# Layer 0's one-hots, made one tile at a time with a per-partition scalar

## What was changed

For layer 0 `one_hots` no longer makes a chunk's four one-hot matrices in one `tensor_tensor` on two broadcast inputs; it makes each tile's matrix by a `tensor_scalar` that compares `iota_f` with one column of `in_window` as a per-partition scalar. The last of them signals `hot_ready`. Layer 1 stays as it was.

```diff
                 tiles = chunk_tiles(c)
+                if L == 0:
+
+                    for t in tiles:
+                        i = nc.vector.tensor_scalar(hot[0][:, c % HOT, t % CHUNK, :], iota_f[:, :], in_window[:, t:t + 1], None,
+                                                    ALU.is_equal)
+                    i.then_inc(hot_ready[0], 1)
+                    return
                 nodes = iota_f[:, :].unsqueeze(1).broadcast_to([P, len(tiles), P])
                 own = in_window[:, tiles.start:tiles.stop].unsqueeze(2).broadcast_to([P, len(tiles), P])
                 nc.vector.tensor_tensor(hot[L][:, c % HOT, 0:len(tiles), :], nodes, own, ALU.is_equal).then_inc(hot_ready[L], 1)
```

## The computation

```python
# layer 0: N = 1250, E = 21250, D = 512, 64 edge features
msg  = jax.nn.relu(x[src] + edge_attr @ W_e + b_e)
aggr = jax.ops.segment_sum(msg, dst, num_segments=x.shape[0])
h    = (1.0 + eps) * x + aggr
h    = silu(bn(h @ W1 + b1));  x = layernorm(x + silu(bn(h @ W2 + b2)))
# layer 1: messages relu([h[src], edge_attr] @ W1.T + b1), summed by dst, @ W2.T, then a GRU cell
```

## Where the time went without the edit

| what | value |
| --- | --- |
| median of 3 runs | 820.01 us (819.88 to 821.44) |
| the profiled execution's own time | 821.56 us |
| its span | 819.3 us |
| granted TensorE clock, mean | 0.996 |
| VectorE (DVE) busy | 633.5 us, 77% |
| GpSimd (POOL) busy | 351.2 us, 43% |
| TensorE (PE) busy | 779.9 us, 95% |
| gathers of layer 0 between 30.2 and 219.8 us (first and last start) | 147, duration 942/946/1458 ns (min/median/max) |

### Its profile

One profiled execution on the slowest core, in us unless ns is written; L12 is line 12 of the kernel. 1 busy time (PEld: TensorE's weight loads), 2 busy tenths in 40 slices (PEclk: granted clock), 3 DMA queues, 4 the chain that ended last, 5 costly groups with the idle time before them and its releaser, 6 DMA issues.

```text
span 819.3 us, 11483 instructions
## 1 busy us (share of the span) xinstructions
PE 779.9 (95%) x3776; PEld 629.1 (77%) x3776; DVE 633.5 (77%) x1131; ACT 454.7 (55%) x819; POOL 351.2 (43%) x377
## 2 busy tenths in 40 slices
PE   6999999889899999999999999999999999999995
PEld 5666656555579999978677788788767898989895
DVE  7899998988889936297699999999986373626255
ACT  4899888888854413214577778778753121111123
POOL 6777777777600000021777777777720000000011
PEclk9999999999999999999999999999999999999999
DMA  7989778777630050023788888888831220200012
GB/s 206 331 296 275 236 233 235 226 225 222 187 104 1 1 205 1 1 90 113 226 262 294 254 259 260 262 259 262 259 104 39 78 78 1 78 0 1 1 52 74
DMA packets 46028, 128.86 MB, mean 157 GB/s; under 512 B 7593, under 2 KB 7849, under 8 KB 45584
## 3 DMA queue, kind: packets, MB, share of 16 engines
q0 software_dynamic: 26720, 87.58, 35.0%
q1 hardware_dynamic: 18756, 40.08, 14.5%
q10 hardware_dynamic: 492, 0.45, 0.2%
HBM read 122.97 MB, written 5.12 MB: 156 GB/s over the span
## 4 chain that ended last, share of the span: by engine, by line
PE 62%; POOL 14%; issue 7%; DMA 7%; DVE 6%; ACT 3%; POOLq 0%; DVEq 0%; ACTq 0%
PE banks L550 36%; POOL raw L485 13%; PE banks L586 11%; DMA raw<-in_x,src_sb 4%; PE banks L616 4%; PE banks L617 4%; DMA raw<-table_dram,src_sb 2%; DVE msg_lo L1232 2%; PE banks L810 1%; PE banks L811 1%; PE banks L818 1%; DVE raw L1240 1%; PE banks L630 1%; PE banks L639 1%; ACT banks L946 1%
## 5 line engine op out<-in xcount | busy, mean ns | idle before, releaser
L485 POOL DMA_INDIRECT raw<-in_x,src_sb x167 | 167.1, 1001 | 52.0 <-issue 44.5
L485 POOL DMA_INDIRECT raw<-table_dram,src_sb x167 | 162.1, 971 | 63.6 <-issue 35.3
L507 POOL TENSOR_TENSOR moments<-moments,minus_half 128x1 f32<-128x1 f32 x32 | 19.9, 621 | 294.1 <-DVE moments L1375 294.1
L1232 DVE SCALAR_TENSOR_TENSOR msg_lo<-banks,msg_hi 128x512 fp32r<-128x512 f32 x191 | 127.0, 680 | 6.3 <-ACT msg_hi L991 5.4
L946 ACT ACTIVATE banks<-raw 128x512 f32<-128x512 f32 x166 | 99.2, 598 | 55.3 <-DMA raw<-table_dram,src_sb 24.6
L616 PE MATMUL banks<-msg_hi,hot 128*128 128x512 f32 x293 | 116.1, 396 | 1.2 <-DVE msg_lo L1232 0.6
L617 PE MATMUL banks<-msg_lo,hot 128*128 128x512 f32 x293 | 114.6, 391 | 0.0
L991 ACT ACTIVATE msg_hi<-banks 128x512 fp32r<-128x512 f32 x191 | 108.0, 584 | 1.9 <-DVE banks L1240 1.9
L586 PE MATMUL banks<-We_hi,attr 97*128 97x512 f32 x167 | 87.0, 521 | 16.3 <-ACT banks L946 14.6
L991 ACT ACTIVATE msg_hi<-raw 128x512 fp32r<-128x512 f32 x102 | 64.0, 628 | 31.6 <-DVE raw L1240 30.3
L1240 DVE TENSOR_TENSOR raw<-banks,raw 128x512 f32<-128x512 f32 x102 | 68.9, 676 | 10.0 <-PE banks L586 9.6
(11 more groups left out here) (188 smaller groups left out, 1772.8 us busy)
## 6 DMA issues: line engine op xcount, KB each, us to landing
attr_sb<-in_attr SPq DMA_DIRECT2D x42, 256.0 KB, 3.8
attr_sb<-in_attr SPq DMA_DIRECT2D x42, 128.0 KB, 4.0
Wg_raw<-in_Wg SPq DMA_DIRECT2D x3, 1536.0 KB, 6.3
raw<-in_x,src_sb POOLq DMA_INDIRECT x167, 4.2
raw<-table_dram,src_sb POOLq DMA_INDIRECT x167, 4.0
x_in<-in_x SPq DMA_DIRECT2D x5, 512.0 KB, 9.1
rows<-in_x SPq DMA_DIRECT2D x1, 2560.0 KB, 12.1
table_dram<-table_sb SPq DMA_DIRECT2D x9, 256.0 KB, 2.0
```

The source lines that it names most:

```text
L485: pool.indirect_dma_start(rows_of(L, t), None, tables[L], bass.IndirectOffsetOnAxis(ap=src_sb[:, t:t + 1], axis=0)).then_inc(gathered[t % ...
L507: nc.gpsimd.tensor_tensor(moments[:, slot * 4 + 2:slot * 4 + 3], moments[:, slot * 4 + 1:slot * 4 + 2], minus_half[:, 0:1], ALU.pow).then_ ...
L1232: nc.vector.scalar_tensor_tensor(msg_lo[L][:, t % MSG, :], edge_bank(L, t) if odd(t) or in_bank(L, t) else rows_of(L, t), 0.0, msg_hi[L][: ...
```

## Forecast, written ahead of the run

Layer 0's edge stage was taken as paced by GpSimd and VectorE in lockstep. Some 3 us of new waiting and perhaps 1 us later, against about 2 us given back, made about 2 us slower: 822 us, range 816 to 830.

## Measured

About level: a run takes 0.25% less time than it did.

The changed kernel takes 819.1 us (median of 42 runs) against 820.99 us before (42 runs): a ratio of 0.9975, 95% interval 0.9967 to 0.9984, about 2 us faster. The profiled execution took 817.6 us, its span is 815.3 us. The two profiled executions are thus 4.0 us apart, the medians 1.9 us, so the two traces overstate the difference: single executions of the kernel before spread from 816.7 to 824.4 us, and a trace is one of them.

A forecast was written before the change was run, and what follows sets the result against it.

The forecast's parts named there:

- two engines in lockstep: Layer 0's edge stage, up to about 220 us: GpSimd's gathers and VectorE pace it together, 5.0 us per chunk of four tiles.
- What the new form costs VectorE: Layer 0's one-hots: 208 ns per tensor_scalar, 0.23 us more per chunk, 9.7 us more VectorE over 42 chunks.
- The step that failed: Layer 0, the ramp and 40 to 100 us: added VectorE work exceeds idle time, some 3 us of new buffer waiting.
- perhaps 1 us later: Layer 0 after 100 us: stretches with 4.7 and 7.2 us VectorE idle take their share, perhaps 1 us lost.
- The give-back: Layer 0's gathers: removing a VectorE instruction with two SBUF inputs may shorten outliers, returning about 2 us.
- The prediction's way to a faster kernel: Layer 0: old one-hot causes over half the gathers' excess (189.6 against 182 us), VectorE's extra stays idle: 816 us; faster 0.32.

## Review

### Why the prediction was wrong

The prediction was 2 us slower; the kernel became 2 us faster. Point by point:

- **What bounds layer 0's edges.** The prediction took GpSimd's stream of gathers (the indirect DMAs that fetch the edges' source rows) and VectorE as two engines in lockstep. The traces show GpSimd alone: in all seven, of the two kernels and the experiments, its idle time before the 167 gathers is 51.9 or 52.0 us, and no gather after 30 us waits longer than 0.3 us. What differs is the gathers' busy time, 162.8 to 170.1 us, and the span follows it: span less gather time is 651.4 to 653.6 us in all seven. Much of what is left of the spread lies in layer 1, whose gathers took 161.5 to 164.4 us though its code is the same in all: less these as well, the span is 488.7 to 490.1 us.
- **What the new form costs VectorE.** 208 ns for each tensor_scalar and 9.7 us in all were forecast from kindred rows; measured were 225 ns and about 9.5 us. This term held.
- **The step that failed:** "some 3 us of new waiting for buffers, which GpSimd cannot win back", and perhaps 1 us later. There is none of it: GpSimd's idle time stayed at 52.0 us, and VectorE went from 52.8 to 57.9 of 60 us busy between 160 and 220 us without a gather waiting for it. An engine at 57.5 of 60 us was read as one that must push back; but there are 14 gather buffers between the two engines, and what VectorE still had idle was enough. VectorE work of the same size, added alone to the kernel before, did cost about what the prediction had put down for it (823.7 us against 820.7), but not by that way: there too GpSimd's idle time stayed, at 51.9 us, and the gathers themselves became longer.
- **The give-back.** About 2 us were forecast from taking away the old one-hot, one tensor_tensor of 512 columns per four tiles. The gathers became 3.7 us shorter in one trace of the changed kernel and 2.5 us in a second; 1.3 to 1.5 us of that lie in gathers that start in a one-hot. The mechanism was the one named, its own part somewhat smaller than forecast; the rest came from other instructions. The prediction's way to a faster kernel asked that the old one-hot cause more than half of the gathers' time above their median; over all 167 it caused 1.84 of 9.1 us, and the subtraction that makes the low part of the edge features 4.89.

So the main cause: the end of layer 0 is paced by how long GpSimd's gathers take, and in the traces of the changed kernel they spend 2.5 to 3.7 us less held up at their start by VectorE, where the medians of the timed runs differ by 1.9 us. A gather that starts 0.05 us or more inside a long VectorE instruction with two SBUF inputs is late by the rest of that instruction less 0.13 us. In the seven traces 187 gathers started so, with over 0.16 us left, inside a one-hot, a feature subtraction or a low message made from a gathered row, with two SBUF inputs each; every one was late by that, within 0.01 us. Of the 511 that started so inside an instruction with one of its inputs in PSUM none was late. The old one-hot was such an instruction of 0.68 us and cost the gathers 1.84 us in all; the four short ones cost 0.51 and 0.30 us in two traces. That the gathers' delays set the time was shown apart from the one-hots: with the old one-hots, and the feature subtraction replaced by four short copies with one SBUF input (28.1 us of VectorE in place of 28.8), the gathers fell from 167.1 to 162.8 us and the kernel took 817.3 us against 820.7. That the gain does not come from more VectorE work as such was shown by a run with the old one-hot and a spare tensor_scalar of 128 columns per chunk of four tiles, an addition like the change's: 823.7 us against 820.7. In its one trace, of its slowest execution, gathers that started in the old one-hots lost 4.21 us, 2.4 us more than before, and those in the feature subtraction 6.43, 1.5 us more.

The Trainium skill's page "SBUF — State Buffer", section "Who interferes with whom", says that a VectorE instruction with two SBUF inputs contends with a GpSimd instruction that reads SBUF. The traces agree: 50 gathers of the kernel before that started inside a low message with one input from PSUM and one from SBUF took 0.946 us on average, the 21 inside the feature subtraction 1.179. The same page of the Trainium skill, section "Summary: rules for kernel authors", has the second one to issue blocked until the first finishes. Here a gather came free 0.13 us ahead of that instruction's end in the profile.

Three things stay open. First, the gathers that start in a one-hot explain 1.3 to 1.5 us; the remaining 1.0 to 2.4 us of the shorter gathers come from other VectorE instructions that they met less, and this part differs from trace to trace. Splitting the feature subtraction in four pieces, with its second input kept, cut the gathers' loss there from 4.89 to 1.00 us, yet the time stayed (820.8 against 820.7 us). In its trace the gathers lost more in the untouched one-hots, and it gave VectorE 8.0 us more work. So the phase of the gathers against VectorE's order seems to count as much as one instruction's length; the runs do not part it from the price of the added work, and how to steer it was not found. Second, whether tensor_scalar is better than four tensor_tensor of 128 columns: the latter took 0.9990 of before's time (0.9973 to 1.0007), an interval that overlaps the change's 0.9967 to 0.9984. Third, what the single input adds to the shorter length: four short one-hots with two inputs cost the gathers 0.72 us, with one input 0.51 and 0.30, and a copy of 512 columns with one SBUF input held a gather up by the same rule as the long instructions with two.

### What to carry to other kernels

Where a stage is paced by GpSimd's indirect DMAs, look at the spread of their durations: the excess over the median, sorted by what VectorE runs when each starts, shows what other engines cost them. Long VectorE instructions with two SBUF inputs, and long copies from SBUF to SBUF, are the ones to make shorter, even if VectorE's own work grows by it, as here by 9.5 us. But measure it: a delay taken from one instruction can move to the next, and work put into VectorE's idle time is not free: 0.2 us of it per four tiles made the kernel before 3 us slower.

### What the runs showed of the hardware

- At 128x128 fp32 the one-input form is no faster: tensor_scalar with a per-partition scalar keeps VectorE busy for 225 ns each, tensor_tensor for 223 ns (37.3 us for 167).
- A long one-input copy from SBUF to SBUF delays a gather as the two-input instructions do: the one that started 0.05 us into a copy of 512 columns of 0.42 us took 1.19 us in place of 0.95, and in each of the seven traces one that started 0.16 us into a copy of 0.41 us was 0.12 us late.
- An added VectorE instruction of some 0.2 us per chunk of four tiles, with the engine not full and nobody waiting for it, made the kernel 3 us slower; in its one trace GpSimd's idle time is the same and the gathers are 3.0 us longer, since more of them start early in a one-hot or a feature subtraction.
